# The last layer's experts: norms, routing, slot numbers, scatter and shared expert in one block by batches, resident expert weights, output stored by batches

## What was changed

The layer norm, the RMS norm, the routing, the slot numbers, the scatter and the shared expert become one block, `select_slots`. It works by batches of 4 tiles (512 tokens): the scatters of batch b wait for the slot numbers of batch b only. Scale and shift are applied to tokens in rows, so the layer norm's transposes and the RMS norm's sums on TensorE go; squares are summed on VectorE. The shared expert (gate and up weights in one tile) is computed after the last slot numbers, and the residual and its result wait in one tile. All weights of the 64 experts are loaded into SBUF in that block, in 8 transfers, from a layout that puts a partition's weights side by side. `slot_experts` loads only token rows, through a ring of 8 slots that are loaded again once transposed, has 4 result buffers instead of 2, and its loop is written out. `combine` only gathers and adds, and each batch's output is stored as it is done. Semaphores are used again under new names.

```diff
+def select_slots(core, rms_w, gate_w, w13, w2, sgu, sd, scr):
...
+            @block.sync
+            def _(sp):
+                sp.dma_start(rw[:], rms_w).then_inc(const_loaded.sem, 16)
+                sp.dma_start(gw[:], gate_w).then_inc(const_loaded.sem, 16)
+                sp.dma_start(wgu[:], sgu).then_inc(shared_loaded.sem, 16)
+                sp.dma_start(wd[:], sd).then_inc(shared_loaded.sem, 16)
+                for c in range(4):
+                    part = slice(c * E // 4, (c + 1) * E // 4)
+                    half = slice(c * E // 8, (c + 1) * E // 8)
+                    sp.dma_start(scr.w13[:, part, :], w13[:, part, :]).then_inc(weights.sem, 16)
+                    sp.dma_start(scr.w2[:, half, :], w2[:, half, :]).then_inc(weights.sem, 16)
...
                 pool.wait_ge(*zeroed(16 * ZERO_FILLS))
-                pool.wait_ge(*slot_set(1))
-                for k in range(2):
-                    for t in range(NT):
-                        pool.indirect_dma_start(out=core.slots_in,
-                                                out_offset=bass.IndirectOffsetOnAxis(ap=slot[:, k, t:t + 1], axis=0),
-                                                in_=tokens[:, t, :], in_offset=None, bounds_check=L3_SLOTS - 1,
-                                                oob_is_err=False).then_inc(scattered.sem, 16)
+                for b in range(B):
+                    pool.wait_ge(*n_made(b + 1))
+                    pool.wait_ge(*slot_set(b + 1))
+                    for t in range(Q * b, Q * b + Q):
+                        for k in range(2):
+                            pool.indirect_dma_start(out=core.slots_in,
+                                                    out_offset=bass.IndirectOffsetOnAxis(ap=slot[:, k, t:t + 1], axis=0),
+                                                    in_=xn_tok[:, t, :], in_offset=None, bounds_check=L3_SLOTS - 1,
+                                                    oob_is_err=False).then_inc(scattered.sem, 16)
                 pool.wait_ge(*scattered(16 * 2 * NT))
...
+                turn(0)
+                logits(0)
+                for b in range(B):
+                    if b + 1 < B:
+                        turn(b + 1)
+                    positions(b)
+                    if b + 1 < B:
+                        logits(b + 1)
+                pe.wait_ge(*shared_loaded(32))
+                shared_up(0)
+                for b in range(B):
+                    if b + 1 < B:
+                        shared_up(b + 1)
+                    shared_down(b)
...
+                act.wait_ge(*const_loaded(32))
+                ln.root(act, 0)
+                ln.root(act, 1)
+                ln.normalise_rest(act, 0)
+                ln.root(act, 2)
+                ln.normalise_rest(act, 1)
+                square(0)
+                ln.root(act, 3)
+                ln.normalise_rest(act, 2)
+                root(0)
+                square(1)
+                ln.normalise_rest(act, 3)
+                scale_tokens(0)
+                root(1)
+                square(2)
+                scale_features(0)
+                scale_tokens(1)
+                copy_logits(0)
+                root(2)
+                square(3)
+                scale_features(1)
+                scale_tokens(2)
+                copy_logits(1)
+                root(3)
+                scale_features(2)
+                scale_tokens(3)
+                copy_logits(2)
+                scale_features(3)
+                copy_logits(3)
...
+                def rows(b):
+                    dve.wait_ge(*ln.xn_act(b + 1))
+                    dve.wait_ge(*ln.xn_dve(b + 1))
+                    if b == 0:
+                        dve.wait_ge(*rows_full(2))
+                    mine = h[:, own(b), :]
+                    dve.tensor_tensor(mine, xm[:, own(b), :], over_d(scale_ps, b), ALU.mult).then_inc(scaled.sem, 1)
+                    dve.wait_ge(*scaled(b + 1))
+                    dve.tensor_tensor(mine, mine, over_d(shift_ps, b), ALU.add).then_inc(h_made.sem, 1)
...
+                def place(b):
+
+                    dve.wait_ge(*pos_full(b + 1))
+                    dve.tensor_tensor(wide[:], c_ps[:].unsqueeze(1).broadcast_to([P, 2, Q, E]), hot[:, :, own(b), :], ALU.mult)\
+                       .then_inc(counted.sem, 1)
+                    dve.wait_ge(*counted(b + 1))
+                    dve.tensor_reduce(pos[:, :, own(b)], wide[:], AX_X, ALU.add).then_inc(slot_step.sem, 1)
+                    dve.wait_ge(*slot_step(S_STEPS * b + 1))
+                    for k in range(2):
+                        dve.scalar_tensor_tensor(slot_f[:, k, own(b)], idx_f[:, own(b), k], float(CAP), pos[:, k, own(b)],
+                                                 ALU.mult, ALU.add)
+                    dve.tensor_scalar(over[:, :, own(b)], pos[:, :, own(b)], float(CAP), float(4 * L3_SLOTS), ALU.is_ge,
+                                      ALU.mult).then_inc(slot_step.sem, 1)
+                    dve.wait_ge(*slot_step(S_STEPS * b + 2))
+                    dve.tensor_tensor(slot_f[:, :, own(b)], slot_f[:, :, own(b)], over[:, :, own(b)], ALU.add)\
+                       .then_inc(slot_step.sem, 1)
+                    dve.wait_ge(*slot_step(S_STEPS * b + 3))
+                    dve.tensor_copy(slot[:, :, own(b)], slot_f[:, :, own(b)]).then_inc(slot_set.sem, 1)
...
+                ln.statistics(dve, 0)
+                ln.statistics(dve, 1)
+                ln.variance(dve, 0)
+                ln.statistics(dve, 2)
+                ln.variance(dve, 1)
+                ln.normalise_first(dve, 0)
+                ln.statistics(dve, 3)
+                ln.variance(dve, 2)
+                ln.normalise_first(dve, 1)
+                rows(0)
+                ln.variance(dve, 3)
+                ln.normalise_first(dve, 2)
+                rows(1)
+                mean_square(0)
+                ln.normalise_first(dve, 3)
+                inverse(0)
+                rows(2)
+                mean_square(1)
+                inverse(1)
+                dve.wait_ge(*iotas(1))
+                dve.tensor_copy(iota[:], iota_i[:]).then_inc(iotas.sem, 1)
+                dve.memset(before[:, 0, :], 0.0).then_inc(before_made.sem, 1)
+                dve.wait_ge(*iotas(2))
+                choose(0)
+                rows(3)
+                mean_square(2)
+                place(0)
+                inverse(2)
+                choose(1)
+                mean_square(3)
+                place(1)
+                inverse(3)
+                choose(2)
+                place(2)
+                choose(3)
+                place(3)
+                for b in range(B):
+                    shared_product(b)
+                    if b:
+                        base(b - 1)
+                base(B - 1)
...
+def slot_experts(core, rms_w, scr):
...
+    NW, RING, YR = L3_E // G, 8, 4
...
+                for i in range(NW):
+                    if i >= RING:
+                        sp.wait_ge(*xb_turned(i - RING + 1))
+                    sp.dma_start(xb[:, i % RING], src[i]).then_inc(ring[i % RING].sem, 16)
...
+                pe.wait_ge(*weights(128))
+                for i in range(NW + 2):
+                    if i < NW:
+                        pe.wait_ge(*ring[i % RING](16 * (i // RING + 1)))
+                        if i >= 2:
                             pe.wait_ge(*xt_made(i - 1))
...
+                            dve.wait_ge(*stored[n % YR](16 * (n // YR)))
+                        dve.tensor_copy(y[:, n % YR], y_ps[:, n % 2, :].rearrange("p (j d) -> p j d", j=G))\
                            .then_inc(yb_copied.sem, 1)
...
+                    pool.wait_ge(*yb_copied(n + 1))
+                    pool.dma_start(dst[n], y[:, n % YR]).then_inc(stored[n % YR].sem, 16)
...
+def combine(core, scr, out):
...
+        @block.sync
+        def _(sp):
+            for b in range(B):
+                sp.wait_ge(*x_done(b + 1))
+                sp.dma_start(out_v[b], core.x[:, Q * b:Q * b + Q, :]).then_inc(stored.sem, 16)
+            sp.wait_ge(*stored(16 * B))
...
+                dve.tensor_tensor(xb, xb, ab, ALU.add).then_inc(x_done.sem, 1)
...
-    "l3_w13": lambda a: a["L3_ffn_w13"],
-    "l3_w2": lambda a: a["L3_ffn_w2"],
-    "l3_sg": lambda a: a["L3_ffn_sw_gate"],
-    "l3_su": lambda a: a["L3_ffn_sw_up"],
+    "l3_w13": lambda a: a["L3_ffn_w13"].transpose(1, 0, 2),
+    "l3_w2": lambda a: a["L3_ffn_w2"].reshape(L3_E // 2, P, P).transpose(1, 0, 2),
+    "l3_sgu": lambda a: np.concatenate([a["L3_ffn_sw_gate"], a["L3_ffn_sw_up"]], 1),
...
-            layer_norm(core, 3, 1)
...
-                rms_norm(core, "l3", 3, 1, 1e-6, d["l3_rw"], xn_tok, xn)
-                route(core, 3, L3_E, d["l3_gw"], None, "softmax", source=xn, chosen=(hot, ws, idx_f))
-                dispatch(core, hot, ws, idx_f, slot, xn_tok)
-                slot_experts(core, d["l3_rw"], d["l3_w13"], d["l3_w2"], y)
```

(199 more changed lines are left out.)

286 lines of the change are left out of this document (108 added, 178 removed).

## The program it belongs to

```python
h = _layernorm(x, axis=-1) * (1 + cb) + sb
x = x + gb * _L3_ffn_ref(h, ...)
...
def _L3_ffn_ref(hidden_states, rms_w, gate_w, w13, w2, sw_gate, sw_up, sw_down):
    x = _rmsnorm(hidden_states, rms_w).reshape(-1, Hh)
    probs = jax.nn.softmax(x @ gate_w.T, axis=-1)
    topk_w, topk_ids = jax.lax.top_k(probs, 2)
    topk_w = topk_w / jnp.sum(topk_w, axis=-1, keepdims=True)
    flat_e = topk_ids.reshape(-1)
    order = jnp.argsort(flat_e)
    se, tok = flat_e[order], order // 2
    pos = jnp.arange(se.shape[0]) - starts[se]
    pos_c = jnp.minimum(pos, 128)
    buf = jnp.zeros((64, 129, 128)).at[se, pos_c].set(x[tok])
    g, u = jnp.split(jnp.einsum('ech,ehf->ecf', buf[:, :128], w13), 2, axis=-1)
    yb = jnp.einsum('eci,eih->ech', jax.nn.silu(g) * u, w2)
    moe_out = zeros.at[tok].add(w_slot[:, None] * yb[se, pos_c])
    shared = jax.nn.silu(x @ sw_gate) * (x @ sw_up) @ sw_down
    return moe_out + shared + hidden_states
```

## Where the time went without the edit

| what | value |
|---|---|
| time, median of 3 executions | 2372.89 us (2370.61 to 2373.16) |
| profiled execution: its own time, and its span | 2377.69 us, 2375.7 us |
| granted TensorE clock, mean of the profiled execution | 0.887 |
| busy share of the span: TensorE, VectorE, ScalarE, GpSimd | 81%, 69%, 52%, 41% |

### One profiled run, no edit

How to read it: one execution, slowest core, us unless ns; L and a number is a source line. 1 busy time by engine, 2 the same in 40 slices (tenths; PEclk the granted TensorE clock), 3 DMA queues, 4 the chain that set the end, 5 groups by cost and what they waited for, 6 DMA issues and landing times. The chain is left out here.

```text
span 2375.7 us, 32985 instructions
## 1 busy us (share of the span) xinstructions
PE 1933.9 (81%) x10196; PEld 1259.3 (53%) x10196; DVE 1646.1 (69%) x3039; ACT 1227.3 (52%) x2166; POOL 969.9 (41%) x1601
## 2 busy tenths in 40 slices
PE   5999999985999599975999974599699999964162
PEld 4655555543777244433777762488455555533161
DVE  4778777755999366645999964599777777755032
ACT  3666666634788345543555543255566666631020
POOL 4466666642221323322112100133467777740515
PEclk8999999996999689886999976699799999985585
DMA  4122332232110000002111000244123333320262
GB/s 145 14 27 27 30 32 28 27 23 77 61 64 14 9 1 1 1 1 83 42 56 38 18 0 7 78 140 139 30 22 33 34 35 32 32 21 1 79 198 59
DMA packets 121004, 104.77 MB, mean 44 GB/s; under 512 B 23868, under 2 KB 103415, under 8 KB 120695
## 3 DMA queue, kind: packets, MB, share of 16 engines
q1 hardware_dynamic: 117528, 94.61, 20.5%
q0 software_dynamic: 3328, 8.33, 1.2%
HBM read 74.36 MB, written 11.80 MB: 36 GB/s over the span
## 5 line engine op out<-in xcount | busy, mean ns | idle before, releaser
L760 ACT ACTIVATE probs_t<-p_ps 128x512 f32<-128x512 f32 (+3 forms) x512 | 258.3, 517 | 214.8 <-PE p_ps L636 198.6
L826 DVE TENSOR_REDUCE neg_max<-s_ps 128x1 fp32r<-128x512 f32 (+3 forms) x512 | 296.5, 579 | 70.1 <-PE s_ps L619 43.5
L1719 DVE TENSOR_TENSOR a_low_e<-weighed_e,a_high_e 128x512 fp32r<-128x512 f32 (+1 forms) x324 | 257.4, 795 | 0.3
L650 PE MATMUL o_ps<-probs_t,v 128*64 128x512 f32 (+3 forms) x1024 | 234.4, 537 | 2.4 <-POOL probs_t L512 2.2
L80 PE MATMUL up_ps<-h_high_e,w_high_e 128*128 128x512 f32 (+1 forms) x520 | 209.8, 403 | 20.6 <-DVE h_low_e L1743 19.2
L1660 ACT CAST a_high_e<-weighed_e 128x512 fp32r<-128x512 f32 (+1 forms) x324 | 199.2, 615 | 41.9 <-DVE weighed_e L1714 41.4
L632 PE MATMUL p_ps<-q_parts,k_parts_a 128*128 128x512 f32 (+3 forms) x512 | 216.4, 423 | 0.0
L1446 POOL TENSOR_TENSOR w_high_e<-w_slot_e,zeros 128x256 fp32r<-128x256 f32 (+3 forms) x49 | 63.1, 1289 | 365.9 <-PE up_ps L82 213.2
L82 PE MATMUL up_ps<-h_high_e,w_low_e 128*128 128x512 f32 (+1 forms) x520 | 207.0, 398 | 0.0
L81 PE MATMUL up_ps<-h_low_e,w_high_e 128*128 128x512 f32 (+1 forms) x520 | 206.7, 398 | 0.0
L616 PE MATMUL s_ps<-k_parts_a,q_parts 128*128 128x512 f32 (+3 forms) x512 | 184.4, 360 | 11.8 <-DVE z_inverse L840 11.6
(11 more groups left out here) (333 smaller groups left out, 4516.6 us busy)
## 6 DMA issues: line engine op xcount, KB each, us to landing
g_slot_e<-g_rows SPq DMA_DIRECT2D x66, 512.0 KB, 3.8
h_feat<-z_inverse SPq DMA_DIRECT2D x512, 32.0 KB, 2.8
slots_in<-zeros SPq DMA_DIRECT2D x16, 256.0 KB, 4.4
wq_slot<-l_wq SPq DMA_DIRECT2D x64, 64.0 KB, 2.3
wk_slot<-l_wk SPq DMA_DIRECT2D x64, 64.0 KB, 2.0
w_slot_e<-l_w SPq DMA_DIRECT2D x16, 256.0 KB, 2.9
se_xb<-slots_in SPq DMA_DIRECT2D x16, 256.0 KB, 3.7
se_w<-l_w SPq DMA_DIRECT2D x16, 256.0 KB, 3.7
```

The lines of the kernel that those rows point to most:

```text
L650: mm = pe.matmul(o_ps[half(h), g % 2, seen(c)], core.v[:, batch(g) * Q + c, f:f + DV], pt[:, j % 4, c, seen(c)], start=c == 0, stop=c == Q ...
L760: act.activation(pt[:, j % 4, i, seen(i)], p_ps[:, i % 2, seen(i)], ACT.Exp).then_inc(probs.sem, 1)
L826: dve.tensor_reduce(nm[:, j % 2, i:i + 1], s_ps[:, i % 2, 0:keys(i)], AX_X, ALU.max, negate=True)\
L1719: dve.tensor_tensor(a_lo[:, u % 4, :], a_f[:, u % 4, :], a_hi[:, u % 4, :].bitcast(F32), ALU.subtract)\
```

## Measured

The kernel now needs 2.9% less time.

The changed kernel takes 2305.32 us (median of 4 executions, 2304.05 to 2306.66) where the kernel before took 2373.02 us beside it: a ratio of 0.9712 with a 95% interval of 0.9700 to 0.9723, or 67.7 us less. The profiled spans are 2304.9 and 2375.7 us, 70.8 us apart, and the trace places all of it in the last expert half.

A forecast was written before the change was run, and what follows sets the result against it. The prediction took a chain of four waits with little overlap, not TensorE, as the limit where the change acts. Terms of 36 + 23 + 2 = 61 us off 2372.9 gave 2312 us, 2300 to 2328 in 8 of 10 cases.

The forecast's parts named there:

- The scatters' term: Before the expert windows: the first scatter starts 36 us earlier, near 2160.5, and the 32 scatters keep 1.28 us each.
- about 7 us was forecast: Slot numbers: a later batch costs VectorE about 7 us, less than the 10.2 us of 8 scatters.
- The 23 us of VectorE work: Ahead of the first scatter: about 23 us of layer norm, row scaling, choosing and placing on VectorE.
- the 5 us for handoffs: Ahead of the first scatter: 5 us added for VectorE's handoffs with ScalarE and TensorE.
- The windows' term: Expert windows, first to last store: resident weights and a deeper ring give 15 steps of 2.4 us, saving 23 us.
- The start of 15 us stays: Start of the expert windows: its 15 us were to stay unchanged.
- The gathers kept their pace: Gathers after the expert windows: they keep their pace of 1.3 us, as the shared expert beside them was hidden.
- The end: End of the kernel: storing the output by batches gives about 2 us.
- The way to a slower kernel: Scatters: VectorE's work and weight traffic hold up GpSimd, 3.3 us each instead of 1.28, costing 65 us; slower: chance 0.02.

## Afterwards

### Why the prediction was right, and where its terms were off

The prediction was 2312 us, from 36 us for scatters that start earlier, 23 us for faster expert windows and 2 us at the end, 61 us in all; the kernel takes 2305.3 us, 67.7 us less than before.

**Main cause.** The last expert half was a chain of waits in series. Earlier scatters took 37.65 us out of it and windows that no longer wait for loads 30.3 us, of 70.8 us in the profiles. First, the scatters start 37.65 us earlier, counted from the first layer norm statistic (65.31 us before, 27.66 after), and still take 39.91 us. With nothing changed but that all scatters wait for the last batch's slot numbers, the first scatter starts 23.2 us later and the kernel takes 23.7 us more by its ratio to the kernel before: that much is the overlap by batches. The other 14.4 us come from the merged block. They were not taken apart by a run; the trace of before shows where VectorE idled in the separate blocks, and after the change its longest wait there is 3.65 us. In the timeline of before these are the RMS norm's first VectorE operation and the copy of the router's logits:

```profile
2153.34 0.17 DVE L1879 TENSOR_SCALAR rms_ms_l<-rms_s_l 128x16 f32<-128x16 f32 x1 [13.23 <-PE rms_s_l L1862]
...
2171.67 1.23 DVE L1347 COPY logits_r<-logits_ps 128x1024 f32<-128x1024 f32 x1 [8.49 <-PE logits_ps L1318]
```

Second, the 16 expert windows take 31.90 instead of 59.25 us from the first result store to the last, and the first store follows the last scatter 2.98 us sooner.

**Where the windows' time went.** The prediction saw TensorE wait for weights and credited resident weights and a deeper ring together. The runs take this apart. With the weights loaded in the windows again but the ring of 8 kept, the windows take 33.25 us (37.70 in the old pieces of 512 bytes); with the weights resident but the old ring of 4, which is loaded again only when a window's last matmul is done, 39.05 us; with both put back, 52.68 us. So neither the bytes nor the ring is the cost by itself. What counts is how long before its use a load is issued. A slot of the old ring was freed one window before it was needed again, so two windows took one load from issue to use and the compute from there to the next issue. In the timelines of SyncE and TensorE of the kernel before, the three loads of a window and its first transposes:

```profile
2256.03 0.38 SPq L2158 DMA_DIRECT2D se_xb<-slots_in  x1
2256.51 0.45 SPq L2159 DMA_DIRECT2D se_w<-l_w  x1
2257.15 0.37 SPq L2160 DMA_DIRECT2D se_w<-l_w  x1
...
2261.89 1.11 PE L2172 MATMUL se_t<-ident,se_xb 128*128 128x128 f32 x4 [3.81 <-DMA se_w<-l_w]
```

That is 5.9 us, the longest of five. From this issue to the one at 2299.98 the kernel before makes five such pairs in 43.95 us: 26.4 us of loads (4.3 to 5.9 us each) and 17.5 us of compute (2.6 us in two pairs, 4.0 to 4.3 us in three), together 4.4 us per window. The sum that led to the run with both parts put back, (2.2 us of compute + 5.9) / 2 = 4.05 us, lies near the mean step, 59.25 / 15 = 3.95, partly by luck: it takes the longest load and too short a compute, and the mean holds steps at both ends that wait for no load. In the run with both put back the same five pairs take 38.06 us, 3.8 us per window, with loads of 4.9 us in the mean. With resident weights and the old ring they take 26.89 us, 2.7 us per window, with loads of 2.9 us. And with 4 slots and 2 result buffers that are loaded again as soon as their rows are transposed, three windows ahead, the windows take 32.74 us. Resident weights shorten the load, an earlier release hides it. From the 52.68 us with neither, resident weights alone take 13.6 us off, the ring of 8 freed early with 4 result buffers alone 15.0, and both together 20.8: the two gains overlap.

The Trainium skill's page DMA: Bandwidth & Descriptors, section Anatomy of one DMA, gives a transfer issued by GpSimd a fixed cost of about 2.0 us plus its bytes at 436 GB/s, and says that most of the fixed part is the confirmation at the end. By that page a 256 KB result store is estimated at 2.6 us; the changed kernel's trace has 2.7 us from issue to landing, which agrees. With the weights loaded beside the windows, and the transfer engines busy for 0.9 of the time or more, the same store took 5.9 us, which that sum does not give.

**The terms.** The scatters' term was right, 36 us forecast and 37.65 measured: the first slot numbers stand at 2158.8 us, and the later ones follow in 8.6, 8.3 and 6.5 us, each less than the 10.2 us of 8 scatters (about 7 us was forecast). The 23 us of VectorE work that it put ahead of the first scatter is more than its items add up to, 18.5 to 19.9 us; the trace has 21.5 us busy and 5.2 us idle there until the first slot numbers stand, so that with the 5 us for handoffs the forecast of 28 us met the measured 27.66. The windows' term was too small, 23 against 27.35 us: 2.4 us per step was taken, allowing for 0.5 MB of rows and results per window, while the measured step is 2.22 us, 31.90 us in all with shorter last steps. Transfers set no limit: at 201 GB/s TensorE waited for rows only before the first window. "The start of 15 us stays" was the step that failed: from the last scatter to the first result store 2.98 us went, because the first windows no longer wait for weights; with the weights back in that block it takes 20.9 us again, against 17.5 (before: 20.5). The gathers kept their pace as forecast, 41.4 us from the first to the last before and 41.5 after. The end gave 3.07 us instead of 2: the last operation on the output ends 2.7 us before the end of the span, 5.7 before.

In the profiles the change is worth 70.8 us, in the timed executions 67.7. What of this comes from the profiled executions stays open; the kernel before took 2377.69 us in its profile and 2372.89 as a median of its first three timings.

**The way to a slower kernel** in the prediction was that VectorE's work and the weight loads hold up the scatters. They did not: with VectorE busy for 15.96 of 20 us the scatters kept 1.28 us each, and the weights were moving only before the first of them. The Trainium skill's page SBUF — State Buffer, section Who interferes with whom, says that a VectorE instruction in a two-port mode, which copies and casts can enter, blocks GpSimd and can starve it while it writes descriptors, and that a probe saw this from copies but not from products of two tensors or reductions, though a product of two inputs in SBUF contends with GpSimd's reads. Beside the scatters VectorE mostly ran such products, reductions (0.69 us for 128x512) and index searches, so the trace agrees but does not test the lock.

**What stays open.** With both parts of the windows put back they take 52.68 us, not 59.25. The traces show where most of these 6.6 us lie. From the first store to the last, in the kernel before and in that run (columns as in the busy times by stretch):

```profile
2257.51:2316.76 59.25, 38.31 (x270) 36.40 (x268) 22.23 (x43) 16.21 (x26) 11.39 (x15) 0.88 0.68 199
```

```profile
2219.58:2272.26 52.68, 34.30 (x270) 31.83 (x268) 22.24 (x43) 16.22 (x26) 11.38 (x15) 0.97 0.74 222
```

The 270 matmuls kept TensorE busy for 4.0 us longer in the kernel before, at a mean granted clock of 0.88 instead of 0.97. There the clock stood at its lower level (0.50, 1.2 GHz) for parts of four windows, after waits of 2.4 to 3.8 us; in that run for part of one, after a wait of 2.4 us. Over the five pairs the compute took 4.0 us more, and the loads 1.8 us more. Why the clock fell after these waits and not after others (of 2.3 and 3.0 us in the kernel before) no run shows, nor why its loads were longer. The kernel before also had a loop over registers, which that run had not; no run put it back. A wait list that names no cause does not show its price:

```profile
PEld se_t L2172 <- issue: 9.9, 3, 4.0
```

Those three come where the three passes of the loop begin, but TensorE's own rows put the same waits down to the weight transfers, as the row at 2261.89 above does.

### What to carry to other kernels

When a pipeline's steps come in pairs with gaps between, compare the time from a load's issue to its use with the compute that lies between the two, before blaming bandwidth: here half the sum of the two gives 4.4, 3.8 and 2.7 us per window in three kernels while the ring sets the pace, and freeing a slot of the old ring after its first reader, not its last, gave back 6.3 of the 7.2 us that the larger ring and more buffers gave with it. Stages that must meet in HBM (slot numbers, then scatters) are worth cutting into batches when the issuing engine's pace, here 10.2 us per batch, is longer than the work that makes the next batch, here 8.6 us at most.

### What the runs showed of the hardware that was not expected

Loading 6.3 MB of weights beside the windows kept the 16 transfer engines at 0.9 of their time or more and moved 318 to 393 GB/s over some 34 us, and the windows lost 1.35 us by it. A load issued far enough ahead could take 6.0 us to land, where it took 4.5 with the weights resident, and TensorE waited only 0.6 us for loads between the first and the last store. In pieces of 512 bytes the same traffic ran at about 290 to 360 GB/s and cost 4.45 us more.

In the kernel before, the granted clock fell to 0.50 in windows that followed a wait for loads, and the compute between a load's use and the next issue then took 4.0 to 4.3 us instead of 2.6: a wait for a load cost more than its own length.
